# Hidden activations of the expert blocks: kept in PSUM in place of an SBUF buffer

**Profile.** How to read it: one execution, slowest core, us unless ns; L and a number is a source line. 1 busy time by engine, 2 the same in 40 slices (tenths; PEclk the granted TensorE clock), 3 DMA queues, 4 the chain that set the end, 5 groups by cost and what they waited for, 6 DMA issues and landing times.

```text
span 418.2 us, 8429 instructions
## 1 busy us (share of the span) xinstructions
PE 324.6 (78%) x2474; PEld 252.5 (60%) x2477; DVE 284.7 (68%) x621; ACT 211.1 (50%) x608; POOL 271.8 (65%) x258
## 2 busy tenths in 40 slices
PE   5899998777978888898514894869999999998300
PEld 4678775554756556566303682758888888887200
DVE  6898988865797987979607663535566666666367
ACT  2887117577426405424432542446666666666263
POOL 4879358896668888877656366756665665666600
PEclk9999999898999989989555696869999999999855
DMA  8960000000000100001111422112222222211198
GB/s 232 336 186 0 2 0 0 4 0 1 2 0 32 33 20 32 22 25 38 46 39 49 118 73 70 50 54 82 70 71 78 79 78 78 77 33 42 44 350 252
DMA packets 23958, 29.26 MB, mean 70 GB/s; under 512 B 3806, under 2 KB 18569, under 8 KB 23916
## 3 DMA queue, kind: packets, MB, share of 16 engines
q1 hardware_dynamic: 18934, 19.02, 15.6%
q0 software_dynamic: 4544, 9.38, 6.8%
q10 hardware_dynamic: 438, 0.33, 0.3%
HBM read 16.04 MB, written 12.67 MB: 69 GB/s over the span
## 4 chain that ended last, share of the span: by engine, by line
PE 44%; DVE 16%; issue 15%; ACT 12%; POOL 10%; DMA 2%; POOLq 0%; SPq 0%; DVEq 0%; ACTq 0%
PE ps L1198 8%; POOL y_rows L522 7%; PE ps L1197 4%; PE ps L1400 4%; PE ps L1404 3%; PE ps L1399 3%; PE ps L1369 3%; PE ps L1371 3%; PE ps L1370 3%; ACT xs L632 3%; DVE work L870 2%; PE ps L1169 2%; DVE y_s L887 2%; PE ps L1351 2%; POOL x_rows L487 1%
## 5 line engine op out<-in xcount | busy, mean ns | idle before, releaser
L522 POOL DMA_INDIRECT y_rows<-kvt,yid x78 | 86.3, 1106 | 58.7 <-ACT kvt L709 38.5
L487 POOL DMA_INDIRECT x_rows<-rows,pos_i x64 | 64.5, 1008 | 29.3 <-issue 17.7
L454 POOL TENSOR_TENSOR kvt<-qk,v 128x1024 f32<-128x1024 f32 x32 | 67.5, 2137 | 23.4 <-PE ps L1202 13.7
L1198 PE MATMUL ps<-kvt,tri 128*128 128x384 f32 (+1 forms) x192 | 71.4, 484 | 10.7 <-DVE work L870 8.8
L1078 DVE CAST wraw<-wraw 128x1024 f16<-128x1024 f32 x39 | 27.4, 702 | 61.6 <-ACT wraw L701 51.5
L701 ACT ACTIVATE wraw<-ps,b1s 128x256 f32<-128x256 f32 x156 | 61.3, 487 | 3.0 <-PE ps L1371 2.8
L1198 PEld LDWEIGHTS ps<-kvt,tri 128*128 128x128 f32 x192 | 37.7, 203 | 31.7 <-issue 15.6
L1399 PE MATMUL ps<-w,wraw 128*128 x312 | 49.3, 222 | 3.5 <-issue 3.5
L1400 PE MATMUL ps<-w,wraw 128*128 x312 | 49.0, 223 | 2.3 <-issue 2.2
L1369 PE MATMUL ps<-wraw,w1h 128*128 128x256 f16 x156 | 44.9, 288 | 5.3 <-issue 2.5
L1082 DVE TENSOR_TENSOR wraw<-wraw 128x1024 f16<-128x1024 f32 x39 | 47.8, 1226 | 1.3
(11 more groups left out here) (215 smaller groups left out, 668.0 us busy)
## 6 DMA issues: line engine op xcount, KB each, us to landing
wraw<-x_rows SPq DMA_DIRECT2D x39, 130.0 KB
qk<-y_rows SPq DMA_DIRECT2D x8, 512.0 KB, 6.6
wraw<-in_L_ffn_W_dram SPq DMA_DIRECT2D x1, 2048.0 KB, 11.0
out_dram<-x SPq DMA_DIRECT2D x8, 256.0 KB, 4.2
x<-in_L_attn_x_dram SPq DMA_DIRECT2D x3, 512.0 KB, 8.0
y_rows<-kvt,yid POOLq DMA_INDIRECT x78
x_rows<-empty SPq DMA_DIRECT2D x9, 130.0 KB, 2.8
x_rows<-rows,pos_i POOLq DMA_INDIRECT x64
```

The costliest lines, as they stand in the source:

```text
L454: nc.gpsimd.tensor_tensor(kvt[:, u % RING, a].rearrange("p (j h i) -> p j h i", j=DH, i=DH), k.unsqueeze(1).broadcast_to([P, DH, H, DH]), ...
L487: nc.gpsimd.indirect_dma_start(out=x_rows, out_offset=bass.IndirectOffsetOnAxis(ap=pos_i[:, c, t:t + 1], axis=0), in_=rows[:, t, :], in_of ...
L522: nc.gpsimd.indirect_dma_start(out=y_rows, in_=ysb[:, n % YG, g], in_offset=None, out_offset=bass.IndirectOffsetOnAxis(ap=yid[:, n, g:g + ...
L1198: nc.tensor.matmul(o, tri[:, :], kv[a][:, cols], start=(a == 0), stop=True)
```

**Starting point.**

| what | value |
|---|---|
| time, median of 3 runs | 422.4 us (422.18 to 424.44) |
| the profiled execution: time, span | 420.03 us, 418.2 us |
| TensorE matmul busy | 324.6 us (78%) |
| VectorE, ScalarE, GpSimd busy | 284.7, 211.1, 271.8 us |
| expert blocks | about 250 to 393 us of the span |
| 300 to 340 us, TensorE busy, granted clock | 38.5 of 40 us, 1.00 |
| one block there (copy of y to copy of y, 307.77 to 311.37) | 3.6 us |
| L1078, cast of 128x1024, SBUF to SBUF, x39 | 702 ns each |
| L1082, subtraction of 128x1024, all in SBUF, x39 | 1226 ns each |
| L701, rectification of 128x256, x156 | 487 ns each (4 in a row: 1.57 us) |

**Task.**

```python
def _L0_ffn_ref(input_emb, W1, b1, W2, b2, Wr, br):
    logits = jnp.einsum('bsd,de->bse', input_emb, Wr) + br
    route_w = jax.nn.softmax(logits, axis=-1)
    _, topk_idx = jax.lax.top_k(route_w, TOP_K)
...
    h = jax.nn.relu(jnp.einsum('bsd,edh->ebsh', input_emb, W1) + b1[:, None, None, :])
    expert_out = jnp.einsum('ebsh,ehd->ebsd', h, W2) + b2[:, None, None, :]
    return jnp.einsum('bse,ebsd->bsd', routed, expert_out)
x = x + _L0_attn_ref(_layernorm(x, axis=-1), ...)
x = x + _L0_ffn_ref(_layernorm(x, axis=-1), ...)
```

**Modification.**

`hid` goes. ScalarE writes the rectified values over the product in PSUM, and the cast and the subtraction read them from there. The PSUM banks of a block are thus in use until the subtraction is done, and `up(n)` waits for `lo_done` of block n-2 in place of `hid_done`. `hidden(n)` has no wait for `lo_done` any more.

```diff
-        hid = in_w(2 * HC * SLOTS).rearrange("p (b c n) -> p b c n", b=2, c=HC)
...
                 act.wait_ge(up_done, n + 1)
-                if n >= 2:
-                    act.wait_ge(lo_done, n - 1)
                 for c in range(HC):
                     at = c % 2 * SLOTS
-                    ins = nc.scalar.activation(hid[:, n % 2, c], ps[:, 2 + 2 * (n % 2) + c // 2, at:at + SLOTS], ACT.Relu,
-                                               bias=b1s[:, bass.ds(e * HC + c, 1)])
+                    o = ps[:, 2 + 2 * (n % 2) + c // 2, at:at + SLOTS]
+                    ins = nc.scalar.activation(o, o, ACT.Relu, bias=b1s[:, bass.ds(e * HC + c, 1)])
                 ins.then_inc(hid_done, 1)
...
+            def inner(n):
+                return ps[:, 2 + 2 * (n % 2):4 + 2 * (n % 2), :].rearrange("p b (h n) -> p (b h) n", n=SLOTS)
+
             def hidden_high(n):
                 dve.wait_ge(hid_done, n + 1)
                 if n >= 2:
                     dve.wait_ge(down_done, n - 1)
-                nc.vector.tensor_copy(hh[:, n % 2], hid[:, n % 2]).then_inc(hi_done, 1)
+                nc.vector.tensor_copy(hh[:, n % 2], inner(n)).then_inc(hi_done, 1)
 
             def hidden_low(n):
                 dve.wait_ge(hi_done, n + 1)
-                nc.vector.tensor_tensor(hl[:, n % 2], hid[:, n % 2], hh[:, n % 2], ALU.subtract).then_inc(lo_done, 1)
+                nc.vector.tensor_tensor(hl[:, n % 2], inner(n), hh[:, n % 2], ALU.subtract).then_inc(lo_done, 1)
...
                 if n >= 2:
-                    pe.wait_ge(hid_done, n - 1)
+                    pe.wait_ge(lo_done, n - 1)
```

**After the run.** The kernel now needs 4.3% more time.

The kernel after the change takes 441.6 us (median; 439.8 to 443.6) against 423.3 us before (421.2 to 425.0), each of ten runs: 18.3 us more, a ratio of 1.043 (95% interval 1.040 to 1.046). The profiled execution took 442.4 us with a span of 440.6 us. All times in this document are of fast executions; two slow ones (487 us) of the changed kernel with its cast doubled are left out.

A forecast was written before the change was run, and what follows sets the result against it. A loop over TensorE and ScalarE, 7.2 us per two blocks, was taken to bound the expert blocks; 1.6 to 2.5 us more per pair over some 30 of 39 blocks gave plus 24 to 37 us: 449 us, 436 to 463.

The forecast's parts named there:

- The main cause: Expert blocks: PSUM banks come free only after VectorE's subtraction, two microseconds later than the rectification; VectorE enters the loop.
- The slower cast: VectorE's cast in the expert blocks reads PSUM: 1.2 us for 1024 elements in place of 0.69.
- what is given back: Copy of y comes 1.4 us after the down product; up to 0.9 of that may be given back.
- The 2.5 us: Cast and subtraction enter the loop of two expert blocks: 0.04 + 1.2 + 0.04 + 1.2 us added.
- The way to the other side: GpSimd's two scatters a block really close the loop; 0.3 us a block goes, about 413 us; faster 0.06.

**Why the prediction came out right in direction and near the low end in size.**

The prediction was 449 us, between 436 and 463, and slower with a chance of 0.91. The measured 441.6 us lies in the range, 7 us under the likeliest case. It lies in it by the width of the range, not by the sum: the terms added up to 24 to 37 us more, some 446 to 459 us, and the 18.3 us measured are less than the least of that.

- **The main cause, forecast and shown.** With the hidden values kept in PSUM, the banks come free only after VectorE's subtraction, so VectorE enters the loop by which TensorE's up product of block n waits for block n-2. With that wait changed alone, and everything left in SBUF, the kernel took 434.9 us against 422.3: 12.6 of the 18.3 us by the times, and 9.8 of 17.2 us by the copies of y of the expert blocks.
- **The slower cast, forecast and shown.** From PSUM it took 1.224 us in place of 0.702; the forecast had 1.2. In the Trainium skill, the page "VectorE: DVE Perf Modes" says under "Why PSUM operands drop a tier" that an operand in PSUM keeps an fp32 operation at one element a cycle; this trace agrees by those two numbers, and by the subtraction, which stayed at 1.22 us. The loop of two blocks grew by as much, from 7.93 us with the wait changed alone to 8.45 us, and this makes the remaining 6 us. The cast done twice added 22.7 us to the changed kernel and 1.5 us to the kernel before, so it is the place in the loop that gives the cast its price.
- **The term that was mis-sized: what is given back.** The prediction added 2.5 us to a loop of 7.2 us for two blocks (copy of y, rectification, up product, down product, copy of y) and took back at most 0.9 us of the lag between the down product and the copy of y. The 2.5 us were right: the way from the rectification's end to the up product grew from 0.25 to 2.77 us. But the lag, from the start of the last down matmuls, fell from 2.02 to 0.65 us, so 1.37 us came back, and a pair of blocks grew by 1.13 us (2 x 0.566) and not by 1.6 to 2.5. Over 27 steady blocks that is 15.3 us, where the prediction had 24 to 37 us for 30.
- **Where the lag came from.** The prediction called up to 0.9 us of it a wait for something other than TensorE and left open what. It hung on the second scatter of the block before. With that scatter left out, the lag was 0.65 us and the kernel took 395.9 us in place of 422.3. So the kernel before was paced through GpSimd: copy of y, 0.66 us to the first scatter, 1.26 us to the second, 1.68 us until the copy of the next block: 3.60 us, which is the block's time. In most of its blocks the down matmuls ended 0.2 to 0.4 us after the second scatter's start; in the changed kernel they end 1.5 to 2.8 us after it, and the lag is gone.
- **The way to the other side was half right.** The prediction's rival, that the two scatters close the loop before, was borne out. Its time of 413 us was not, although the scatters did get shorter (1106 to 957 ns) without a cast from SBUF to SBUF beside them; with the wait changed alone and the cast left in SBUF they stayed at 1099 ns. The page "GPSIMD Engine Reference" of the Trainium skill, under "1. Specifications", tells of contention of GpSimd with VectorE instructions in a two-port mode or with two inputs in SBUF, and the traces agree in direction, by those numbers. The shorter scatters were worth nothing, because the loop through VectorE had become the longer one: with one scatter a block the changed kernel kept its pace, 4.22 us a block.
- **The same change without the scatters' cover.** With one scatter a block the change costs 39.0 us (395.9 to 434.8), more than twice the 18.3; by the copies of y of the expert blocks it is 34.3 us and 17.2. A block takes 1.18 us more (3.04 to 4.22) in place of 0.57. So the late copy of y had been hiding half of the change's cost.
- **Not settled.** How a scatter delays TensorE's signal to ScalarE isn't shown. In the kernel before, the copy of y came 1.65 to 1.72 us after the second scatter's start in most steady blocks. But with the casts doubled one copy came only 0.21 us, and another 0.96 us, after the start of a scatter that began before their matmuls had ended, both without a lag. So a scatter's start alone doesn't hold the signal back for a fixed time; what else it takes was not tried. Some 1 us between the 17.2 us of the expert blocks and the 18.3 us of the medians isn't settled either: the way from the first up product to the first copy of y grew by 0.8 us (10.4 to 11.2), but the granted clock differed there too (0.95 and 0.86 from 235 to 250 us).

**What to carry to other kernels.**

When a buffer is dropped and a product stays in PSUM, look at who waits for those banks: the wait moves from the first reader to the last, and every operation between the two enters that loop, divided by the number of bank sets (here two). Where a stage has several loops of nearly one length, closing the arithmetic of one of them isn't enough: an unexplained lag in it, here 1.4 us of 7.2, can be the trace of another loop, and it can absorb part of what is added. Shorter instructions on an engine are a gain only while that engine is in the longest loop: here the scatters became 0.15 us shorter and nothing came of it.

**What the runs showed of the hardware.**

- In the steady blocks ScalarE's copy began 0.65 us after the first of the last eight down matmuls in the kernel with one scatter a block and in the changed kernel, and 2.02 us after it in the kernel before, where GpSimd had begun an indirect scatter, in most blocks 0.2 to 0.4 us before these matmuls ended. Dropping one of two scatters a block brought it back to 0.65 us and the kernel down by 26.5 us. With the casts doubled, two copies came after 0.65 us in spite of such a scatter (begun at 283.53 and 350.92 us).
- An indirect scatter's instruction took 0.96 us, and 1.25 us where a cast of 0.69 us from SBUF to SBUF began while it ran (309.69 and 310.13 us in the kernel before).
- A cast of 128x1024 from fp32 to fp16 on VectorE took 0.70 us from SBUF and 1.22 us from PSUM; the subtraction of the fp16 half from the fp32 values took 1.23 us with both in SBUF and 1.22 us with the fp32 values in PSUM.
- ScalarE's rectification of 128x256 took 464 ns into PSUM and 487 ns into SBUF.
